# First rows of a graph network made on chip, a one-pass router and a split last tile, in a fused tower on one Trainium2 core

## The chip, the cores and the metric

The kernel runs on one core of one Trainium2 chip. The metric is the device time of one execution in microseconds (us). A core has five engines with an instruction queue each: TensorE (PE in the profile; PEld are its weight loads), VectorE (DVE), ScalarE (ACT), GpSimd (POOL) and SyncE (SP), which here only issues transfers (DMAs). They meet through semaphores alone.

## The reference

x has the shape (32, 64, 75, 3): 2048 frames with 75 vertices and 3 channels. Three blocks follow.

```python
# 1: three graph layers (3 -> 128 -> 128 -> 64 channels), relu on the first two
x = jnp.einsum('btvc,co->btvo', x, W)
x = jnp.einsum('uv,btvo->btuo', A, x)
x = (x + b - m) * (g * jax.lax.rsqrt(v + EPS)) + be
# then the mean over the vertices: one token of 64 channels for each frame
# 2: a mixer (short convolution, running sum, gates) and an MLP with gelu, layer norms in front
# 3: causal attention (4 heads), then a mixture of experts:
#    8 experts, a router takes the best 2 of each token,
#    out = h + sum over experts of gate * (silu(f @ w1) * (f @ w3)) @ w2
```

## The kernel before, in words

**Layers and steps.** The graph layers run in 171 steps of 12 frames (SF). One iteration of TensorE's `tile` does layer 0 of step s+2, the mix with A of step s+1 (`mix`) and layer 1 of step s (`layer1`). Layer 0 multiplies the 21 rows of `gxr` (A times x, in three bf16 parts of which six products are kept, and three rows for the shifts) with the weights `w0_b`; ReLU of one half is on ScalarE, of the other on VectorE (L1382). ScalarE copies the mixed values (`gh`), VectorE takes the low part (`gl`, L1377), layer 1 adds three one-pass products. GpSimd weighs the result (L1151), VectorE sums it (L1402). Five rounds of 8 steps run in a hardware loop, the rest is unrolled.

**Where the rows come from.** For each group of 96 frames (8 steps), `gx_sums` multiplies x with A into bank 7 of PSUM, ScalarE and VectorE split the sums into three bf16 parts (`gx_parts`), SyncE stores them to DRAM and loads them back, spread into rows of `gxr` (`load_rows`), in halves of 48 frames. For the first group this is a chain of its own, since nothing else is there to do: TensorE is kept running with matmuls on zeros (`keep_running`, counts in `WARM`). `buf_g`, which holds `gxr`, is first filled with ones by GpSimd (L1143).

**The head.** The queues at the start are written out by hand. VectorE computes the inverse root of layer 0's variance, the three parts of the first sums, then the scaled and split weights `w0_b` (L1338 to L1348), then the same for the other two layers (`rsqrt`, `bn_shift`, `last_layer_weights`). GpSimd clears some tiles and then signals `h2_free` and `h2_ready`, which layer 1 of step 0 waits for. Layer 0 of step 0 waits for `rows_loaded[0]`.

**Tokens in groups.** The 16 tiles of 128 tokens go through blocks 2 and 3 in four groups of four tiles, in pieces that are put beside the steps: tables (`FIRST_GROUP` to `LAST`) name for each piece the step at which each engine does it. Groups 1 and 3 use bank 7 (`bank_of`), the one that `gx_sums` writes at every eighth step. The router (`router`, L754) multiplies the tokens with 8 columns in float32.

**Experts.** 88 blocks (8 chunks of two tiles, 11 hidden blocks each): `up` makes the hidden values (L869, L870), ScalarE and VectorE gate them (L980, L1397), `down` multiplies with w2 (L884) into bank 4 or 5, one for each tile of the chunk. VectorE weighs all experts of a tile with its gates (`weigh`, L1692), GpSimd adds them up (`expert_sum`). The down products of the last four blocks are done at the very end, first for tile 14, then for tile 15; then tile 14 is summed on GpSimd (L1283) and stored by ScalarE's queue, tile 15 on VectorE (L1709, L1712) and stored by SyncE.

## Time and profile before

| | |
|---|---|
| median of 3 runs | 843.99 us (843.82 to 844.12) |
| profiled execution | 844.2 us, span of the trace 842.4 us |
| TensorE (PE) busy | 827.7 us |
| VectorE (DVE) busy | 654.2 us |
| ScalarE (ACT) busy | 565.8 us |
| GpSimd (POOL) busy | 477.6 us |
| chain that ended last, by engine | PE 87%, DVE 7%, ACT 3%, issue 1%, DMA 1% |

An engine that is busy for nearly the whole span sets the time; what the others do matters only where that engine waits for them. The chain of waits is followed back from the last instruction, at each step to what released it. A matmul's duration in the timeline contains its way through the array, so the distance between two starts is what one costs in a row of them.

### The profile page before, as it was taken

The page shows a single profiled execution, that of the slowest core. Times are in us where ns is not written, and L with a number is a line of the kernel's source. Part 1 is how long each engine was busy: PE and PEld are TensorE (multiplying, and loading weights), DVE is VectorE, ACT ScalarE, POOL GpSimd, SP SyncE. Part 2 cuts the span into 40 slices and gives each one's busy share as a digit, 9 for nine tenths or more (in the row PEclk, how much of TensorE's full clock was granted, in tenths as well). Part 3 has the DMA queues.
Part 4 walks back from the last instruction along what each step waited for, and adds up shares of the span by engine and source line. Part 5 has one row for each costly group of instructions (what it writes and reads, how often), then busy time and mean ns, then how long its engine had stood idle before and what let it go on. Part 6 is the DMA issues. An engine that isn't in the chain of part 4 may idle for free.

```text
span 842.4 us, 17522 instructions
## 1 busy us (share of the span) xinstructions
PE 827.7 (98%) x6732; PEld 784.2 (93%) x6732; DVE 654.2 (78%) x1123; ACT 565.8 (67%) x941; POOL 477.6 (57%) x723
## 2 busy tenths in 40 slices
PE   8999999999999999999999999999999999999997
PEld 8999999999999999999999999889999998899897
DVE  6777777877889778788889778688876978876566
ACT  2676776786786866776786676667766677645643
POOL 2556565567857566457655748556566754464233
PEclk9999999999999999999999999999999999999999
DMA  5101100100100101001010010010100100000000
GB/s 190 60 2 23 23 6 17 23 10 16 24 4 21 21 4 25 12 12 25 1 24 18 7 23 13 13 19 5 24 12 14 23 1 14 2 4 4 8 4 10
DMA packets 25285, 16.00 MB, mean 19 GB/s; under 512 B 22387, under 2 KB 24037, under 8 KB 24960
## 3 DMA queue, kind: packets, MB, share of 16 engines
q1 hardware_dynamic: 24974, 14.90, 7.4%
q8 instruction: 45, 0.74, 0.4%
q14 instruction: 24, 0.20, 0.1%
q10 hardware_dynamic: 242, 0.16, 0.1%
HBM read 11.68 MB, written 3.38 MB: 18 GB/s over the span
## 4 chain that ended last, share of the span: by engine, by line
PE 87%; DVE 7%; ACT 3%; issue 1%; DMA 1%; SPq 0%; DVEq 0%
PE ps L506 40%; PE ps L492 9%; PE ps L515 8%; PE ps L516 7%; PE ps L517 7%; PE ps L884 4%; PE ps L869 2%; PE ps L870 1%; PE ps L481 1%; DVE buf_r L1377 1%; PE ps L661 1%; PE ps L700 1%; PE ps L640 1%; PE ps L648 1%; DVE buf L1692 1%
## 5 line engine op out<-in xcount | busy, mean ns | idle before, releaser
L1151 POOL TENSOR_TENSOR buf<-buf,mean_a 128x300 f32<-128x300 f32 x510 | 382.5, 778 | 278.7 <-ACT buf L933 274.0
L506 PE MATMUL ps<-gcn_sb,buf 113*128 113x150 f32 x2736 | 388.9, 294 | 1.2 <-DVE buf_r L1377 1.0
L506 PEld LDWEIGHTS ps<-gcn_sb,buf 113*128 113x128 f32 x2736 | 358.9, 189 | 2.1 <-DVE buf_r L1377 1.6
L923 ACT ACTIVATE buf_r<-ps 128x450 fp32r<-128x450 f32 x342 | 185.5, 547 | 107.3 <-PE ps L506 107.3
L1377 DVE TENSOR_TENSOR buf_r<-ps,buf_r 128x450 fp32r<-128x450 f32 x342 | 209.2, 623 | 56.0 <-ACT buf_r L923 54.8
L933 ACT ACTIVATE buf<-ps,c,bn_t 128x900 f32<-128x900 f32 x171 | 188.3, 1101 | 87.7 <-PE ps L517 86.6
L1402 DVE TENSOR_REDUCE buf<-buf 128x12 f32<-128x900 f32 (+1 forms) x171 | 184.6, 1079 | 1.1 <-POOL buf L1151 0.9
L1382 DVE TENSOR_SCALAR buf<-ps 113x512 f32<-113x512 f32 x171 | 117.8, 689 | 84.4 <-PE ps L492 82.9
L515 PE MATMUL ps<-buf_r,w1g_h 128*128 128x450 f32 x342 | 144.0, 421 | 0.3 <-ACT buf L933 0.2
L517 PE MATMUL ps<-buf_r,w1g_l 128*128 128x450 f32 x342 | 125.7, 367 | 0.0
L516 PE MATMUL ps<-buf_r,w1g_h 128*128 128x450 f32 x342 | 125.6, 367 | 0.0
L492 PEld LDWEIGHTS ps<-w_b,buf_g 128*113 128x113 bf16 x1368 | 99.2, 131 | 15.2 <-issue 3.2
L927 ACT ACTIVATE buf<-ps 113x512 f32<-113x512 f32 x171 | 100.7, 589 | 14.2 <-PE ps L492 13.7
L492 PE MATMUL ps<-w_b,buf_g 128*113 128x128 bf16 x1368 | 104.7, 219 | 1.4 <-DMA buf_g<-gx_rows 0.7
L517 PEld LDWEIGHTS ps<-buf_r,w1g_l 128*128 128x128 f32 x342 | 64.3, 188 | 6.0
L515 PEld LDWEIGHTS ps<-buf_r,w1g_h 128*128 128x128 f32 x342 | 64.3, 188 | 4.0 <-ACT buf L933 1.4
L516 PEld LDWEIGHTS ps<-buf_r,w1g_h 128*128 128x128 f32 x342 | 65.2, 191 | 2.9
L980 ACT ACTIVATE buf<-ps 128x256 f32<-128x256 f32 (+1 forms) x88 | 32.5, 385 | 44.3 <-PE ps L870 43.1
L1397 DVE TENSOR_TENSOR buf_g<-buf,ps 128x256 f32<-128x256 f32 (+1 forms) x88 | 34.3, 416 | 29.4 <-ACT buf L980 29.0
L869 PE MATMUL ps<-f_r,w_h 128*128 128x256 f32 (+1 forms) x176 | 51.1, 317 | 1.3 <-DVE buf_g L1397 1.3
L884 PE MATMUL ps<-moe_sb,buf_g 128*128 128x128 f32 (+2 forms) x352 | 50.7, 272 | 1.5 <-DVE buf L1692 0.9
L884 PEld LDWEIGHTS ps<-moe_sb,buf_g 128*128 128x128 f32 (+1 forms) x352 | 45.5, 190 | 2.7 <-DVE buf L1692 1.2
(181 smaller groups left out, 636.9 us busy)
## 6 DMA issues: line engine op xcount, KB each, us to landing
buf_g<-gx_rows SPq DMA_DIRECT2D x43, 63.3 KB
gx_rows<-gx_parts SPq DMA_DIRECT2D x21, 126.6 KB, 3.7
moe_sb<-moe SPq DMA_DIRECT2D x1, 2064.0 KB, 13.2
x_tile<-x SPq DMA_DIRECT2D x21, 84.4 KB, 3.6
buf_g<-gx_rows SPq DMA_DIRECT2D x42, 42.2 KB
tail_sb<-tail SPq DMA_DIRECT2D x1, 1397.5 KB, 8.5
buf_g<-gx_rows SPq DMA_DIRECT2D x43, 21.1 KB
gcn_sb<-gcn SPq DMA_DIRECT2D x1, 574.0 KB, 4.1
```

The source lines that it names most:

```text
L492: mm = pe.matmul(ps[0:BR, 2 * b // BLOCKS, b % (BLOCKS // 2) * C1:(b % (BLOCKS // 2) + 1) * C1], gxr[:, half, at:at + BR], w0_b[:], start= ...
L506: mm = pe.matmul(g_ps[:, v, at:at + 2 * V], h1[:, par, b, :], g("mix", BR)[:, b % 2 * 2 * V:(b % 2 + 1) * 2 * V], start=(k == 0), stop=(k ...
L515: pe.matmul(h2_ps[:, v, :], w1g_h[:], gh[:, par, cols], start=True, stop=False)
L516: pe.matmul(h2_ps[:, v, :], w1g_h[:], gl[:, par, cols], start=False, stop=False)
L517: mm = pe.matmul(h2_ps[:, v, :], w1g_l[:], gh[:, par, cols], start=False, stop=True)
L884: mm = pe.matmul(ps[:, tile_bank(n), e * C:(e + ne) * C], hh[0:rows, b, t * P:(t + 1) * P], m("w2", rows)[:, b * 2 * C:(b * 2 + ne) * C], ...
L923: act.activation(gh[:, par, v * HALF:(v + 1) * HALF], g_ps[:, v, :], ACT.Copy).then_inc(g_high, 1)
L933: act.activation(split(h2[:, par, :], 2), h2_ps, ACT.Relu, bias=c1[:, 0:1], scale=bn_t[:, 1, C1:C1 + 1]).then_inc(h2_ready, 1)
L1151: a = pool.tensor_tensor(split(h2w[:, par, :], SF)[:, cols, :], split(h2[:, par, :], SF)[:, cols, :], mean_a[:].rearrange("p (a v) -> p a ...
L1377: dve.tensor_tensor(gl[:, par, cols], g_ps[:, v, :], gh[:, par, cols].bitcast(F32), ALU.subtract).then_inc(g_ready, 1)
L1382: dve.tensor_scalar(h1[:, par, BLOCKS // 2:, :].rearrange("v k c -> v (k c)"), h1_ps[:, 1, :], 0.0, None, ALU.max).then_inc(h1_ready[1], 1)
L1402: dve.tensor_reduce(sums[:, col], split(h2w[:, par, :], SF), AX.X, ALU.add).then_inc(h2w_free, 1)
```

## The change

**Step 0 on chip.** 216 columns `x_first` are added to the first load: the first 12 frames of x, each channel repeated for the six products. 12 matmuls with A put the 18 rows of step 0 straight into PSUM (24 passes); ScalarE rounds them (`x0_high`), VectorE forms the parts that each row needs with factors in `x_part`. So layer 0 of step 0 waits for `x0_ready` and `w0_ready`, and the loads of the first half leave its 12 frames out (`skip`). The zero matmuls go from 22, 50, 64, 12 to 22, 38, 8. They stand ahead of the sums, ahead of layer 0 of step 0 and behind the mean.

**Order at the head.** Layer 0 of step 1 is done before mix 0. `w0_b` is computed on GpSimd in 14 operations, its scratch moved into `h2w`; a part of the last layer's weights goes to GpSimd too, behind `bn1_ready` and ahead of its token for layer 1. The mean and the rest of the constants are computed behind the ReLUs of steps 0 and 1 on VectorE. The fill with ones is split: 1200 columns on GpSimd, 2400 on VectorE.

**Router.** Its weights are split into two fp32r parts (`router_w`, 16 columns), the tokens are taken as fp32r, and VectorE adds the two results.

**Table.** In the second group the fold of the keys and what follows it, up to the scores of the first half, are one step later.

**Last two tiles.** The last four down blocks go to banks 6 and 7. Experts 0 to 5 of tiles 14 and 15 can so be weighed and added before the last products end: tile 14 with scaled copies on ScalarE and additions on GpSimd, tile 15 with multiply-adds on VectorE.

```diff
-WARM = (22, 50, 64, 12)
+WARM = (22, 38, 8)
...
+EARLY_EXPERTS = 6
...
-    rotate_1=86, fold=88, keys_a=89, keys_b=89, make_values=90, copy_values=91, scores_0=91, mask_0=94,
+    rotate_1=86, fold=89, keys_a=90, keys_b=90, make_values=91, copy_values=92, scores_0=92, mask_0=94,
...
-        def load_rows(engine, part, half):
+        def load_rows(engine, part, half, skip=0):
 
             n, row = 3 - part, (0, 3, 5)[part] * CIN
-            engine.dma_start(gxr[row:row + n * CIN, half, :],
-                             gx_rows[part:part + 1, :, half * GF // 2:(half + 1) * GF // 2, :]
-                             .rearrange("p c f v -> p c (f v)").to_broadcast([n, CIN, GF // 2 * V])
+            engine.dma_start(gxr[row:row + n * CIN, half, skip * V:],
+                             gx_rows[part:part + 1, :, half * GF // 2 + skip:(half + 1) * GF // 2, :]
+                             .rearrange("p c f v -> p c (f v)").to_broadcast([n, CIN, (GF // 2 - skip) * V])
...
+                        load_rows(sp, part, half, SF if (j, half) == (0, 0) else 0)
...
+                    if made is not None and b % (BLOCKS // 2) == 0:
+
+                        pe.wait_ge(made, 2 * b // BLOCKS + 1)
...
+            for f in range(SF):
+                half, n = divmod(f, SF // 2)
+                mm = pe.matmul(g_ps[0:X0, half, n * V:(n + 1) * V], g("x_first", V)[:, f * X0:(f + 1) * X0], g("at", V),
+                               start=True, stop=True)
+                if n == SF // 2 - 1:
+                    mm.then_inc(x0_summed, 1)
             keep_running(WARM[1])
+            pe.wait_ge(w0_ready, 1)
+            layer0(0, made=x0_ready)
             pe.wait_ge(gcn_rest_loaded, 16)
-            pe.matmul(ps[:, 0, 0:V], g("mean_v", V), g("a", V), start=True, stop=True).then_inc(mean_summed, 1)
-            pe.wait_ge(w0_ready, 1)
-            pe.wait_ge(first_stored, 16)
+            pe.matmul(ps[:, 5, 0:V], g("mean_v", V), g("a", V), start=True, stop=True).then_inc(mean_summed, 1)
             keep_running(WARM[2])
-            pe.wait_ge(mean_ready, 1)
-            pe.wait_ge(rows_loaded[0], LOADS)
-            layer0(0)
-            keep_running(WARM[3])
             pe.wait_ge(h1_ready[0], 1)
             pe.wait_ge(h1_ready[1], 1)
+            pe.wait_ge(rows_loaded[0], LOADS)
+            layer0(1)
             mix(0)
-            layer0(1)
             pe.wait_ge(w1g_low, 1)
...
+                if g == 0:
+                    pe.wait_ge(router_parts, 2)
                 for k in range(GT):
                     j = g * GT + k
-                    mm = pe.matmul(ps[:, bank_of(g), k * NE:(k + 1) * NE], f_r[:, j * P:(j + 1) * P].bitcast(F32),
-                                   w("router"), start=True, stop=True)
+                    mm = pe.matmul(ps[:, bank_of(g), k * 2 * NE:(k + 1) * 2 * NE], f_r[:, j * P:(j + 1) * P],
+                                   router_w[:], start=True, stop=True)
                 mm.then_inc(lg_summed[g % LANES], 1)
...
+                    late = k >= MOE_BLOCKS - LAG
+                    if k == MOE_BLOCKS - LAG and t == 0:
+
+                        pe.wait_ge(lg_ready[(NG - 1) % LANES], (NG - 1) // LANES + 1)
+                    bank = late_bank(n) if late else tile_bank(n)
+                    mm = pe.matmul(ps[:, bank, e * C:(e + ne) * C], hh[0:rows, b, t * P:(t + 1) * P],
+                                   m("w2", rows)[:, b * 2 * C:(b * 2 + ne) * C],
+                                   start=b == 0 or k == MOE_BLOCKS - LAG,
+                                   stop=b == NHB - 1 or k == MOE_BLOCKS - LAG - 1, skip_group_check=True)
                 if b == NHB - 1:
                     mm.then_inc(eo_summed, 1)
+                if k == MOE_BLOCKS - LAG - 1:
+                    mm.then_inc(early_summed, 1)
...
+            for half in range(2):
+                act.wait_ge(x0_summed, half + 1)
+                act.activation(x0_high[:, half, :], g_ps[0:X0, half, :], ACT.Copy).then_inc(x0_cast, 1)
...
+            j = TILES - 2
+            act.wait_ge(early_summed, 1)
+            act.wait_ge(out_ready, CHUNKS - 1)
+            for e in range(EARLY_EXPERTS):
+                act.activation(eo[:, 0, e * C:(e + 1) * C], ps[:, tile_bank(j), e * C:(e + 1) * C], ACT.Copy,
+                               scale=gate[:, j, e:e + 1]).then_inc(tile_gated, 1)
+            act.wait_ge(eo_summed, CHUNKS)
+            for e in range(EARLY_EXPERTS - 1, NE):
+                act.activation(eo[:, 1, e * C:(e + 1) * C], ps[:, late_bank(j), e * C:(e + 1) * C], ACT.Copy,
+                               scale=gate[:, j, e:e + 1]).then_inc(tile_gated, 1)
...
-            pool.memset(w0_b[:], 0.0).then_inc(pad_rows, 1)
-            pool.memset(buf_g[:], TWO_ONES).then_inc(ones_ready, 1)
+            pool.memset(w0_b[:], 0.0)
+            pool.memset(buf_g[:, 0:1200], TWO_ONES).then_inc(ones_ready, 1)
             pool.wait_ge(gcn_loaded, 16)
-            pool.tensor_tensor(w0s[:], g("w0", XR), g("w0_less", XR), ALU.subtract).then_inc(w0_moved, 1)
+            e, t, s = bn_e[0:XR, 0:C1], bn_t[0:XR, 0, 0:C1], bn_t[0:XR, 1, 0:C1]
+            part, high, left = g("part", XR), w0_p[:, 0, :], w0_t[:, 0, :]
+            link(pool.tensor_tensor(w0s[:], g("w0", XR), g("w0_less", XR), ALU.subtract))
+            link(pool.tensor_tensor(w0s[:], w0s[:], g("bn0", XR)[:, 0:C1], ALU.mult))
+            pool.wait_ge(guess_ready, 1)
+            link(pool.tensor_tensor(s, t, t, ALU.mult))
+            link(pool.tensor_tensor(s, s, e, ALU.mult))
+            link(pool.tensor_scalar(s, s, -0.5, 1.5, ALU.mult, ALU.add))
+            link(pool.tensor_tensor(s, s, t, ALU.mult))
+            link(pool.tensor_tensor(w0s[:], w0s[:], s, ALU.mult))
+            link(pool.tensor_tensor(w0s[:], w0s[:], g("w0_more", XR), ALU.add))
+            link(pool.tensor_copy(high, w0s[:]))
+            link(pool.tensor_tensor(left, high, part[:, 0:1].to_broadcast([XR, C1]), ALU.mult))
+            link(pool.tensor_tensor(left, left, w0s[:], ALU.add))
+            link(pool.tensor_copy(w0_p[:, 1, :], left))
+            link(pool.tensor_tensor(w0_t[:, 1, :], w0_p[:, 1, :], part[:, 1:2].to_broadcast([XR, C1]), ALU.mult))
+            pool.tensor_tensor(w0_b[0:XR, :], w0_t[:, 1, :], left, ALU.add).then_inc(w0_ready, 1)
 
             def weigh(par):
 
...
+            s2, c2_of, bn2 = bn_t[:, 1, C1 + 1:], c2[:, 0, :], g("bn2")
+            pool.wait_ge(bn1_ready, 1)
+            link(pool.tensor_tensor(s2, s2, bn2[:, 0:C], ALU.mult))
+            link(pool.tensor_tensor(c2_of, bn2[:, 2 * C:3 * C], bn2[:, 3 * C:4 * C], ALU.subtract))
+            link(pool.tensor_tensor(c2_of, c2_of, s2, ALU.mult))
+            link(pool.tensor_tensor(c2_of, c2_of, bn2[:, 4 * C:5 * C], ALU.add))
+            pool.tensor_tensor(w2s[:, 0, :], g("w2"), s2, ALU.mult).then_inc(w2_scaled, 1)
...
+            acc, late = eo[:, 0, 0:3 * C], eo[:, 1, (EARLY_EXPERTS - 1) * C:]
+            h, out_row = h_tok[:, TILES - 2, :], y_tok[:, TILES - 2, :]
+            pool.wait_ge(tile_gated, EARLY_EXPERTS)
+            link(pool.tensor_tensor(acc, acc, eo[:, 0, 3 * C:6 * C], ALU.add))
+            link(pool.tensor_tensor(acc[:, 0:C], acc[:, 0:C], h, ALU.add))
+            pool.wait_ge(tile_gated, EARLY_EXPERTS + 3)
+            link(pool.tensor_tensor(acc, acc, late, ALU.add))
+            link(pool.tensor_tensor(acc[:, 0:C], acc[:, 0:C], acc[:, C:2 * C], ALU.add))
+            pool.tensor_tensor(out_row, acc[:, 0:C], acc[:, 2 * C:3 * C], ALU.add).then_inc(out_ready, 1)
...
+            dve.memset(buf_g[:, 1200:], TWO_ONES).then_inc(ones_ready, 1)
...
+            x_part = g("x_part", X0)
+            for half in range(2):
+                dve.wait_ge(x0_cast, half + 1)
+                dve.scalar_tensor_tensor(out=x0_left[:, half, :], in0=x0_high[:, half, :], scalar=x_part[:, 0:1],
+                                         in1=g_ps[0:X0, half, :], op0=ALU.mult, op1=ALU.add).then_inc(x0_less, 1)
+                dve.wait_ge(x0_less, 2 * half + 1)
+                dve.tensor_copy(x0_high[:, half, :], x0_left[:, half, :]).then_inc(x0_less, 1)
+                dve.wait_ge(x0_less, 2 * half + 2)
+                dve.wait_ge(ones_ready, 2)
+                dve.scalar_tensor_tensor(out=gxr[0:X0, 0, half * HALF:(half + 1) * HALF], in0=x0_high[:, half, :],
+                                         scalar=x_part[:, 1:2], in1=x0_left[:, half, :],
+                                         op0=ALU.mult, op1=ALU.add).then_inc(x0_ready, 1)
...
+            h1_relu(0, 0)
+            rsqrt(bn_e[:, C1:], bn_t[:, 0, C1:], bn_t[:, 1, C1:])
+            h1_relu(1, 1)
+            bn_shift(s1, c1[:], bn1, 1).then_inc(bn1_ready, 1)
+            dve.wait_ge(mean_summed, 1)
+            dve.tensor_copy(mean_a[:], ps[:, 5, 0:V]).then_inc(mean_ready, 1)
+            dve.wait_ge(w1g_high, 1)
+            dve.tensor_tensor(w1g_l[:], g("w1"), w1g_h[:].bitcast(F32), ALU.subtract).then_inc(w1g_low, 1)
+            dve.nop().then_inc(h2w_free, 2)
+            g_low_part(0, 0)
+            h1_relu(2, 0)
+            last_layer_means()
+            g_low_part(1, 1)
+            h1_relu(3, 1)
+            g_low_part(2, 0)
...
+                parts = ps[:, bank_of(g), 0:GT * 2 * NE].rearrange("p (j a e) -> p j e a", a=2, e=NE)
                 dve.wait_ge(lg_summed[g % LANES], g // LANES + 1)
-                link(dve.tensor_reduce(largest, logits, AX.X, ALU.max))
-                dve.tensor_tensor(l, logits, bcast(largest, NE), ALU.subtract).then_inc(lg_ready[g % LANES], 1)
+                link(dve.tensor_reduce(l, parts, AX.X, ALU.add))
+                link(dve.tensor_reduce(largest, l, AX.X, ALU.max))
...
+            j = TILES - 1
+            row = d_tok[:, j, :]
             dve.wait_ge(resid_ready, NG)
-            dve.tensor_tensor(y_tok[:, TILES - 1, :], eo[:, 1, 0:C], h_tok[:, TILES - 1, :], ALU.add).then_inc(last_ready, 1)
+            dve.wait_ge(early_summed, 1)
+            for e in range(EARLY_EXPERTS):
+                link(dve.scalar_tensor_tensor(out=row, in0=ps[:, tile_bank(j), e * C:(e + 1) * C], scalar=gate[:, j, e:e + 1],
+                                              in1=row if e else h_tok[:, j, :], op0=ALU.mult, op1=ALU.add))
+            dve.wait_ge(eo_summed, CHUNKS + 1)
+            for e in range(EARLY_EXPERTS - 1, NE - 1):
+                link(dve.scalar_tensor_tensor(out=row, in0=ps[:, late_bank(j), e * C:(e + 1) * C], scalar=gate[:, j, e:e + 1],
+                                              in1=row, op0=ALU.mult, op1=ALU.add))
+            dve.scalar_tensor_tensor(out=y_tok[:, j, :], in0=ps[:, late_bank(j), (NE - 1) * C:], scalar=gate[:, j, NE - 1:NE],
+                                     in1=row, op0=ALU.mult, op1=ALU.add).then_inc(last_ready, 1)
```

## Rows read from the trace of the kernel before

**Rows 1.** The page, busy time of the engines: us, share, instructions.

```profile
PE 827.7 (98%) x6732; PEld 784.2 (93%) x6732; DVE 654.2 (78%) x1123; ACT 565.8 (67%) x941; POOL 477.6 (57%) x723
```

**Rows 2.** TensorE's waits over the span: line, releaser, total us, times, longest.

```profile
PE ps L669 <- ACT gx_full L914: 0.9, 1, 0.9
```

**Rows 3.** The chain of waits, 0 to 40 us: start us, us, what.

```profile
6.27 2.87 DMA gx_rows<-gx_parts
...
10.02 3.66 DMA buf_g<-gx_rows
...
27.23 0.45 PE ps L492 x8
27.67 2.11 PE ps L506 x16
```

**Rows 4.** Timeline, 0 to 9 us: start us, us, engine, line, operation, [idle before].

```profile
1.01 3.10 POOL L1143 MEMSET buf_g<- 128x3600 f32 x1
...
3.39 0.79 DVE L1334 TENSOR_SCALAR bn_e<-gcn_sb 21x128 f32<-21x128 f32 x1 [3.39 <-DMA gcn_sb<-gcn]
...
4.15 0.45 POOL L1145 TENSOR_TENSOR w0s<-gcn_sb 21x128 f32<-21x128 f32 x1
4.21 0.94 DVE L1335 RECIPROCAL bn_t<-bn_e 21x128 f32<-21x128 f32 x1
4.29 4.15 PE L523 MATMUL ps<-idle 128*128 128x128 bf16 x50
4.53 0.36 ACT L947 ACTIVATE gx_parts<-ps 96x225 bf16<-96x225 f32 x1 [1.60 <-PE ps L481]
...
5.19 0.31 ACT L941 ACTIVATE bn_t<-bn_t 21x128 f32<-21x128 f32 x1 [0.30 <-DVE bn_t L1335]
```

**Rows 5.** Timeline, 9 to 22 us.

```profile
9.32 3.75 PE L523 MATMUL ps<-idle 128*128 128x128 bf16 x64 [0.65 <-DVE w_b L1348]
...
10.97 0.13 POOL L1249 MEMSET xc_pad<- 128x32 f32 x1 [6.37 <-DVE w1g_l L1357]
...
11.54 0.16 DVE L1325 TENSOR_TENSOR bn_t<-bn_t,gcn_sb 128x1 f32<-128x1 f32 x1
...
12.12 0.16 DVE L1328 TENSOR_TENSOR c<-c,gcn_sb 128x1 f32<-128x1 f32 x1
12.14 0.36 POOL L1255 MEMSET vb<- 64x32 f32 x2
...
13.81 0.63 PE L492 MATMUL ps<-w_b,buf_g 128*113 128x128 bf16 x8 [0.75 <-DMA buf_g<-gx_rows]
...
14.48 0.69 DVE L1382 TENSOR_SCALAR buf<-ps 113x512 f32<-113x512 f32 x1 [2.20 <-PE ps L492]
...
16.63 0.23 DVE L1368 SCALAR_TENSOR_TENSOR w2s<-w2m,w2s 128x64 f32<-128x64 f32 x1
...
21.43 0.47 PE L515 MATMUL ps<-buf_r,w1g_h 128*128 128x450 f32 x1
```

**Rows 6.** Groups by line and shape, GpSimd: count, busy us, mean ns.

```profile
L1283 POOL TENSOR_TENSOR buf<-buf 128x256 f32<-128x256 f32 x1 | 0.7, 722 | 3.6 <-DVE buf L1692 3.6
...
L1283 POOL TENSOR_TENSOR buf<-buf 128x64 f32<-128x64 f32 x1 | 0.4, 379 | 0.1
```

**Rows 7.** The chain of waits, 427.5 to 430 us, the router's passes.

```profile
428.16 0.79 PE ps L754 x8
```

**Rows 8.** Timeline of the tail, 829.8 to 843 us.

```profile
835.71 2.41 PE L884 MATMUL ps<-moe_sb,buf_g 128*128 128x128 f32 x20
...
836.33 0.42 DVE L1397 TENSOR_TENSOR buf_g<-buf,ps 80x256 f32<-80x256 f32 x1 [0.50 <-ACT buf L980]
...
839.83 0.32 POOL L1285 TENSOR_TENSOR y_tok<-buf,h_tok 128x64 f32<-128x64 f32 x1
...
840.52 0.35 SPq L469 DMA_DIRECT2D out<-y_tok  x1
```

**Rows 9.** Windows of 0.2 us: us, busy of each engine, then granted clock (PEclk).

```profile
839.60:839.80 0.20, 0.00 (x0) 0.00 (x0) 0.19 (x1) 0.00 (x0) 0.15 (x1) 0.59 0.00 0
```

113 lines of the change are left out of this document (42 added, 71 removed).

## The prediction

> **What bounds the kernel now.** I read the page's busy times first: TensorE is busy for 827.7 of 842.4 us [rows 1], so nothing but matmul work, idle time of TensorE, the head before its steady flow and the tail after its last matmul can move the time. Work taken from VectorE, ScalarE or GpSimd inside the steady flow is worth nothing. Then TensorE's own waits: they are few, and one of them belongs to a line that the change moves, 0.9 us at the fold of the keys, until ScalarE has copied the group sums out of bank 7 [rows 2]. Then the chain of waits at the head, and the timeline there: the reader is to see that the chain runs through no matmul until 13.81. It goes through the scale of layer 0, the three parts of the sums, their store to DRAM (2.87 us) and their load back as rows (3.66 us) [rows 3], and TensorE, kept running on zeros, waits for that load. Last the timeline of the tail: 2.4 us pass between TensorE's last matmul and the issue of the last output transfer [rows 8].
>
> The profiled execution took 844.2 us with a span of 842.4, 1.8 us around it; the median of the three timed ones is 843.99, 0.2 lower. I sum against 844.2 and take 0.2 off at the end.
>
> **The head: what the new order saves.** Before, the first row matmul starts at 13.81 and layer 1 of step 0 at 21.43 [rows 5]: 7.62 us. Between them stand layer 0 of steps 0, 1 and 2 and the mixes of steps 0 and 1, and the pauses in which ReLUs and copies are waited for. After, layer 0 of step 0 needs no loaded row: it runs on rows made on chip while the load is under way. Behind the landing stand only layer 0 of steps 1 and 2 and two mixes, 2 x 0.45 + 2 x 2.11 = 5.12 us at the steady price [rows 3]. That is 2.5 us less, if the landing stays where it is, if step 0's ReLUs are done by then, and if what follows keeps up. These three in turn.
>
> **Landing.** Two things pull at it. The memset of 3600 columns on GpSimd took 3.10 us, from 1.01 to 4.11, and VectorE's first operation, 21x128, took 0.79 us from 3.39 to 4.18, ending just behind it [rows 4]; an operation of 128x64 took 0.23 [rows 5], so this one should take about 0.3. The change leaves 1200 columns on GpSimd (about 1.0 us) and gives 2400 to VectorE, 2400/3600 x 3.10 = 2.1 us if VectorE is as fast as GpSimd, done by 3.4 even at 2.7 us; so the first operation can end 0.5 us earlier. The reciprocal behind it (0.94) ended at 5.15, while ScalarE's cast ended at 4.89 [rows 4]: at most 0.26 us of that reaches the store. Against it, the first load grows by 216 columns on 75 rows (65 KB), the sums wait for it and the scale's load is queued behind it, and GpSimd's new work can hold up VectorE: 0 to 0.5 us. The row loads of the first half shrink to 36 of 48 frames in each row, which is worth 0 to 0.9 us of 3.66 (a quarter if it were all transfer; but the store, with half the bytes, took 2.87, so size counts for little: I take 0.1). I take 13.7 for the first matmul behind the landing, 13.2 to 14.2 as bounds. The page "SBUF — State Buffer" of the Trainium skill, section "Who interferes with whom", says that VectorE in its two-port mode and GpSimd hold the shared ports by turns and the second one blocks fully: by that rule the trace agrees (0.79 us, ending 0.07 behind the memset); and GpSimd's first subtraction, released by the same load as VectorE's first operation, could cost that one its 0.45 us again; by the one the store starts 0.26 us earlier, by the other as before.
>
> **Step 0's rows and weights.** The 24 small passes of x_first replace 12 zero matmuls in front; at the 0.13 us of a mix pass of twice their columns [rows 3] from 4.3 on, they end near 7.5. ScalarE casts two halves of 18x450, VectorE does three operations for each, 6 x about 0.6 us: ready near 10.0. VectorE does these behind the third part, so the store doesn't wait for them. The slower branch is w0_b, which moves from VectorE to GpSimd: 14 operations of 21x128, of which 12 stand behind the first guess, and that ends at 5.50 [rows 4]. At the 0.45 us of the one such row, plus 0.045 between two linked ones, they take 12 x 0.495 = 5.9: w0_b is ready at 11.4 (at the 0.3 us of VectorE it would be 9.6; at the 0.72 us of a 128x256 addition on GpSimd [rows 6] 14.7). Layer 0 of step 0 then runs at 11.4 and its ReLUs end 0.67 + 0.69 us later [rows 5], at 12.8, 0.8 us ahead of the landing. Cover exists, and it is thin: above 0.52 us an operation it is gone and every further 0.1 us costs 1.2 us.
>
> **What follows the landing.** VectorE: ReLU of step 1 from 14.4 to 15.1, four operations of the shift of bn1 (0.74 us as at 11.54 [rows 5], for all four) to 15.8, the mean copy and the low part of w1 to 16.3, then the low part of step 0's first half to 16.95. TensorE has done layer 0 of step 1, mix 0 and layer 0 of step 2 at 13.7 + 3.0 = 16.7, and mix 1 needs that low part: 0.25 us lost. The wait for bn1_ready that is added on GpSimd holds more: behind it stand five linked operations of 128x64 (0.38 us [rows 6] and 0.045 each, 2.1 us), then the memsets, 10.97 to 12.50 [rows 5], 1.5 us, and only then the token that layer 1 of step 0 waits for: 15.8 + 2.1 + 1.5 = 19.4. TensorE itself would be ready at 16.95 + 2.11 = 19.1. So GpSimd is late next, and layer 1 starts at 19.4 in place of 21.43. **Head: 2.0 us gained**; 0.9 with landing and GpSimd at their late ends, 2.6 at their early ones.
>
> **Router.** Each group had 4 float32 products, each in two passes: 8 passes take 0.79 us of the chain [rows 7]. One-pass fp32r needs 4, each with a weight load of the same 128 columns and 16 moving columns in place of 8: 4 x 0.10 (half) to 4 x 0.13, what a pass of 150 columns takes in the mix (2.11/16 [rows 3]). Four groups save 4 x 0.27 to 4 x 0.40; all of it is TensorE's own time. I take 4 x 0.35, **1.4 us.** The new VectorE reduction (about 0.2 us for each group) and the two 8-column operations that split the router's weights lie beside matmuls; in the last group the logits are out long before a gate is used. If that cover were gone it would cost 4 x 0.2.
>
> **Fold.** The group that writes bank 7 folds its keys at step 89 instead of 88, and step 88 is one that puts group sums into bank 7. The 0.9 us wait [rows 2] falls away; keys, values and scores go one step later, in the same order among themselves, and the mask that reads the scores still comes two steps behind them, so I see nothing new that is waited for. **0.9 us**, 0 if another wait takes its place.
>
> **Tail.** The last 20 down passes run from 835.71 to 838.12, and the last transfer is issued at 840.52, behind VectorE's final addition and 1.9 us before the span ends; GpSimd's last addition ends at 840.15 [rows 8]. After, the last tile is summed on VectorE: six products of experts 0 to 5 from bank 5 behind the last hidden product (836.75 [rows 8]), 6 x 0.26 (0.23 us [rows 5] and 0.03 between two) = 1.6 us, to 838.3, then three more: 839.1. The tile before goes over ScalarE: six scaled copies of 128x64 at 0.2 to 0.26 us (its 21x128 took 0.31, its 96x225 0.36 [rows 4]) from 836.35 to about 837.7; GpSimd then adds 192 columns (between 0.38 and 0.72 us, say 0.6 [rows 6]) and 64 (0.38), waits for the three late copies, and adds 192, 64 and 64: 0.6 + 0.4 + 0.6 + 0.4 + 0.4 with the links is 2.4 us, to 840.1, at best 839.7. The slower branch is thus no longer VectorE at 840.5 but GpSimd at 840.0: **0.5 us**, 0.2 to 0.8; VectorE's 1.4 us would be the whole only if GpSimd's chain were that fast too. The new wait of TensorE for the last logits is met long before.
>
> Sum: 2.0 + 1.4 + 0.9 + 0.5 = 4.8 us. 844.2 - 4.8 = 839.4, and 0.2 lower for the median: **839.2 us**. Own range 837.9 to 840.7.
>
> **Rivals.**
> (a) The clock falls back in the head. TensorE's zeros now end near 9.6, layer 0 of step 0 comes at 11.4, and 8 zeros behind the mean are all until 13.7: two pauses of together 3 us, where before they were 0.65 and 0.75. At the end of the run the granted clock was 0.59 in the mean of 839.6 to 839.8, so it fell in this stretch from 2.4 to 1.2 GHz, with the last matmul at 838.1 [rows 8, 9]: 1.5 us of idling was enough once. After such a fall the passes behind the landing, 5.1 us, cost up to twice as much until it rises again; at the start the 50 zeros from 4.29 took 4.15 us, 83 ns each, against 59 ns for the 64 later [rows 4, 5], so several us of work pass before it rises. Some 1.7 us lost, though part lies in the time that TensorE waits anyway: 840.9. For it speaks the pause; against it that each pause is short and has work behind it.
> (b) The landing comes later or step 0 is not ready, and the head gives nothing: 2.0 us dearer, 841.2. For it speak the larger first load and the thin cover above.
> (c) Slower than before: the weights on GpSimd. The place is w0_b's twelve linked operations. Layer 1 of step 0 starts 0.67 + 0.69 + 5.12 = 6.5 us after layer 0 of step 0, if that is last. The other three parts bring 2.8, so it decides at a start of 21.43 + 2.8 - 6.5 = 17.7, which is (17.7 - 5.5)/12 = 1.02 us an operation; at 1.2 us the time is 846.2. Rows speak against it: 0.45 us for this shape.
> (d) Router and fold give nothing (another wait takes the place; the one-pass product costs what two did): 2.3 us dearer, 841.5. Against it speaks that TensorE has almost no idle time into which the saving could go.
>
> **How the numbers follow.** Forecast 0.58, (a) 0.20, (b) 0.10, (d) 0.07, (c) 0.02, several of them together 0.03 (842.5 to 844). The range runs from 837.7, where landing, router and tail all come out at their early ends, to 841.4. A measurement of this kernel tells 0.2%, 1.7 us, from no change; faster by that means below 842.3: 0.93; within it 0.05; slower 0.02.
>
> **What would show it.** Right: the first layer 0 at 10.5 to 12.3, the second near 13.7, layer 1 near 19.4 with GpSimd's memsets just before it; 4 router passes in a group instead of 8; no wait of the fold for the group sums; the last GpSimd addition ending after VectorE's. Wrong: a granted clock below 1.00 before 25 us, or zeros and mixes at double length; row loads landing after 14.2; layer 0 of step 0 behind 12.3; a new wait of TensorE in steps 88 to 98. If the head came out dearer than before, the sum fails there and not in the steady flow.

## The result and the profile after

The changed kernel takes 838.45 us (median; 838.32 to 838.79), the kernel before 844.09 in the same rounds: a ratio of 0.9934, with a 95% interval of 0.9921 to 0.9947. That is 5.6 us less; 4.8 were forecast. The profiled execution took 838.45 us with a span of 836.2, so the span fell by 6.2 us while the time around it grew from 1.8 to 2.25. That growth is not the head's, the router's or the table's alone (1.84, 1.82 and 1.82 in the runs of each alone) nor the tail's (2.19 with the tail as before); it comes where head, router and table stand together, and its cause stays open.

The page of the changed kernel, busy time and share of each engine, with its instructions, to be held against [rows 1]:

```profile
PE 824.2 (99%) x6660; PEld 781.2 (93%) x6660; DVE 655.7 (78%) x1123; ACT 569.1 (68%) x953; POOL 484.1 (58%) x742
```

TensorE has lost 3.5 us of work and the span 6.2 us: the rest was idle time. The head in the timeline of the changed kernel, against [rows 4] and [rows 5] (start us, us, engine, line, operation, count, idle before):

```profile
3.73 0.21 DVE L1401 TENSOR_SCALAR bn_e<-gcn_sb 21x128 f32<-21x128 f32 x1 [0.38 <-DMA gcn_sb<-gcn]
...
7.84 4.18 PE L539 MATMUL ps<-idle 128*128 128x128 bf16 x38
...
9.96 0.76 DVE L1413 SCALAR_TENSOR_TENSOR buf_g<-buf,gcn_sb 18x450 bf16<-18x450 bf16 x1
...
11.41 0.44 POOL L1211 TENSOR_TENSOR w_b<-buf 21x128 bf16<-21x128 f32 x1
...
11.91 0.66 PE L508 MATMUL ps<-w_b,buf_g 128*113 128x128 bf16 x8
...
12.63 0.61 PE L539 MATMUL ps<-idle 128*128 128x128 bf16 x8
...
13.66 0.63 PE L508 MATMUL ps<-w_b,buf_g 128*113 128x128 bf16 x8 [0.41 <-DMA buf_g<-gx_rows]
...
18.93 0.36 POOL L1321 MEMSET vb<- 64x32 f32 x2
...
19.48 0.48 PE L531 MATMUL ps<-buf_r,w1g_h 128*128 128x450 f32 x1 [0.40 <-POOLq L1324]
```

Step 0's layer 0 now runs at 11.91, ahead of the landing; the second one starts at 13.66, where the first stood at 13.81 before. Layer 1 of step 0 starts at 19.48 instead of 21.43, and its wait names GpSimd's queue (L1324, the token), right behind the memset that ends at 19.29.

The landing hardly moved, but what leads to it did. The store and the load of the rows in the chain of waits, against [rows 3]:

```profile
6.72 2.83 DMA gx_rows<-gx_parts
...
10.43 3.09 DMA buf_g<-gx_rows
```

The store is issued 0.45 us later than before. ScalarE's cast of the sums ends 0.30 us later (5.19 and 4.89), as the sums start at 3.58 and not at 3.31, behind the larger first load; and the operation of VectorE that makes the third part takes longer now that GpSimd's chain for the weights runs beside it. Before and after:

```profile
5.86 0.39 DVE L1312 TENSOR_TENSOR gx_parts<-gx_rest,gx_parts 96x225 bf16<-96x225 f32 x1
...
6.09 0.61 DVE L1381 TENSOR_TENSOR gx_parts<-gx_rest,gx_parts 96x225 bf16<-96x225 f32 x1
```

The load, with 36 of 48 frames, is 0.57 us shorter. The traces of the runs below bear out both: with the head of before the store is issued at 6.27 to 6.28 and the load takes 3.56 to 3.79 us, with the changed head 6.51 to 6.87 and 2.88 to 3.10. The landing itself differs from execution to execution: the matmul behind it starts at 13.53 to 14.01 with the head of before and at 13.32 to 14.03 with the changed one.

The chain of waits at the first router, against [rows 7], and the tail in the timeline, against [rows 8]:

```profile
425.86 0.34 PE ps L775 x4
```

```profile
829.79 2.41 PE L910 MATMUL ps<-moe_sb,buf_g 128*128 128x128 f32 x20
...
830.44 1.34 ACT L1172 ACTIVATE buf<-ps,moe_sb 128x64 f32<-128x64 f32 x6
...
831.86 0.59 POOL L1349 TENSOR_TENSOR buf<-buf 128x192 f32<-128x192 f32 x1 [3.30 <-ACT buf L1172]
...
833.29 0.28 DVE L1785 SCALAR_TENSOR_TENSOR y_tok<-ps,moe_sb,d_tok 128x64 f32<-128x64 f32 x1
...
833.60 0.35 SPq L482 DMA_DIRECT2D out<-y_tok  x1
834.00 0.32 POOL L1354 TENSOR_TENSOR y_tok<-buf 128x64 f32<-128x64 f32 x1
834.35 0.39 ACTq L1179 DMA_DIRECT2D out<-y_tok  x1
```

Four passes take 0.34 us where eight took 0.79. In the tail VectorE is done at 833.57, but GpSimd's branch ends at 834.32 and its transfer is now the last one out.

**Where the time went.** ScalarE copies the group sums once in eight steps, so these copies are landmarks that stand in both traces. The start of the first is 1.94 us earlier (23.98 and 22.04), the thirteenth 2.30 (412.11 and 409.81), the fourteenth, behind the first router, 2.76 (445.90 and 443.14). At step 88 and at the copy behind it:

```profile
545.52 0.34 ACT L914 ACTIVATE gx_full<-ps 96x225 f32<-96x225 f32 x1
```

in the timeline of before, and in that of the changed kernel

```profile
542.70 0.34 ACT L943 ACTIVATE gx_full<-ps 96x225 f32<-96x225 f32 x1
```

are 2.82 us apart; one round later, at 584.32 and 579.81, 4.51. The last 20 down passes start 5.92 us earlier (835.71 and 829.79). So: head 1.95, steady steps up to the first router 0.36, four routers 4 x 0.45, the fold 1.69, together 5.80, and 0.12 in small shifts; the tail adds 0.28 in the span. That is 6.2 us in the span; the time around it gives back 0.45, which leaves the 5.75 us between the two profiled executions (844.2 and 838.45). The experiments take these one by one.

### The profile page after: what moved, and what is told of

Same layout as the page of the kernel before. It is cut to its first block, busy times and chain, and to the rows that moved or that the text cites. A ratio compares the mean times of both kernels' runs of the same rounds, so it can differ in the third digit from the quotient of the medians.

```text
span 836.2 us, 17410 instructions
## 1 busy us (share of the span) xinstructions
PE 824.2 (99%) x6660; PEld 781.2 (93%) x6660; DVE 655.7 (78%) x1123; ACT 569.1 (68%) x953; POOL 484.1 (58%) x742
## 4 chain that ended last, share of the span: by engine, by line
PE 87%; DVE 7%; ACT 3%; issue 1%; DMA 1%; POOL 1%; SPq 0%; POOLq 0%; DVEq 0%
PE ps L522 40%; PE ps L508 9%; PE ps L531 8%; PE ps L532 8%; PE ps L533 8%; PE ps L910 3%; PE ps L890 2%; PE ps L891 1%; PE ps L494 1%; DVE buf_r L1433 1%; PE ps L680 1%; PE ps L719 1%; PE ps L659 1%; PE ps L667 1%; DVE buf L1760 1%
## 5 line engine op out<-in xcount | busy, mean ns | idle before, releaser
L531 PE MATMUL ps<-buf_r,w1g_h 128*128 128x450 f32 x342 | 142.9, 418 | 0.5 <-POOLq L1324 0.4
L531 PEld LDWEIGHTS ps<-buf_r,w1g_h 128*128 128x128 f32 x342 | 64.4, 188 | 4.7 <-ACT buf L962 1.0
```

What stands on the lines that cost most here:

```text
L531: pe.matmul(h2_ps[:, v, :], w1g_h[:], gh[:, par, cols], start=True, stop=False)
```

## Experiments

The kernel before was run again with each set; its median lay between 844.09 and 844.23 us.

### The table alone

```diff
-    rotate_1=86, fold=88, keys_a=89, keys_b=89, make_values=90, copy_values=91, scores_0=91, mask_0=94,
+    rotate_1=86, fold=89, keys_a=90, keys_b=90, make_values=91, copy_values=92, scores_0=92, mask_0=94,
```

> The kernel before with the second group's fold, keys, values and first scores one step later, and nothing else. My prediction put this at 0.9 us, the one wait of the fold for the group sums. The trace of the changed kernel lets me read 1.7 us between the same two group-sum copies (545.5 to 584.3 before, 542.7 to 579.8 after). Theory A: the table alone gives 1.7 us (0.94 the wait, 0.4 the wait of layer 1 for a ScalarE that is held by the key blocks, the rest weight loads that stand in the open behind a wait), so about 842.4 us. Rival B: the table gives 0.9 us (843.2) and the rest came with the earlier start of the head, by another alignment.

Measured: 842.38 us against 844.11, 1.7 us less (ratio 0.9979, 0.9969 to 0.9989). Between the copies at step 88 and 96 lie 37.12 us (545.25 to 582.37), against 38.80 before and 37.11 in the changed kernel. Theory A's time holds and B falls: the table alone is worth the 1.7 us. The timeline of TensorE before, at the fold (weight loads and some rows left out), shows the two waits:

```profile
545.91 1.13 PE L669 MATMUL ps<-buf_ff,tail_sb 128*128 128x256 f32 x4 [0.94 <-ACT gx_full L914]
...
551.11 2.27 PE L506 MATMUL ps<-gcn_sb,buf 113*128 113x150 f32 x16
...
553.54 0.47 PE L515 MATMUL ps<-buf_r,w1g_h 128*128 128x450 f32 x1 [0.15 <-ACT buf L933]
```

and in the changed kernel nothing is waited for in this stretch:

```profile
545.77 1.03 PE L688 MATMUL ps<-buf_ff,tail_sb 128*128 128x256 f32 x4
...
550.44 1.05 PE L611 MATMUL ps<-w2s,buf 128*128 128x128 f32 x8
...
551.78 2.27 PE L522 MATMUL ps<-gcn_sb,buf 113*128 113x150 f32 x16
553.79 0.47 PE L531 MATMUL ps<-buf_r,w1g_h 128*128 128x450 f32 x1
```

The mix that starts at 551.11 is followed by layer 1 after 2.43 us, where 2.01 is usual (551.78 to 553.79): 0.42 us in which layer 1 waits for a ScalarE that had been held for 2.42 us by the four key blocks (from 550.08). One step later the same key blocks fall into the stretch in which the third group's last layer (L611, about 0.9 us) gives ScalarE that time. That is 0.94 + 0.42 of 1.69; of the rest, 0.2 us may be weight loads that stand in the open behind a wait (L669 takes 1.13 us against 1.03, L592 1.16 against 1.05), and 0.1 us is not placed. That the key blocks cause the 0.42 is read from the order in these rows; no run moves them alone.

### The router alone

The edits of `router`, `router_logits` and the two operations that split the weights, in the kernel before:

```diff
-                    mm = pe.matmul(ps[:, bank_of(g), k * NE:(k + 1) * NE], f_r[:, j * P:(j + 1) * P].bitcast(F32),
-                                   w("router"), start=True, stop=True)
+                    mm = pe.matmul(ps[:, bank_of(g), k * 2 * NE:(k + 1) * 2 * NE], f_r[:, j * P:(j + 1) * P],
+                                   router_w[:], start=True, stop=True)
```

> The kernel before with the one-pass router and nothing else. Theory A: 4 passes of about 0.085 us in place of 8 of 0.10 for each of four groups, 4 x 0.45 = 1.8 us less, about 842.3 us, and the steady steps ahead of the first router keep their length (30.86 us for eight steps). Rival B: it gives my forecast of 1.4 us (842.7) and the rest of what the changed kernel won is elsewhere. Rival C: the tile that it adds moves other tiles and shortens the steady steps too, 30.81 us for eight.

Measured: 842.31 us, 1.8 us less (ratio 0.9978, 0.9968 to 0.9988). Around the first router, 412.04 to 445.40, it takes 33.36 us against 33.79 before. Eight steady steps still take 30.85 us (23.91 to 178.17 is five rounds). Theory A holds.

### The head alone

The changed kernel with router, table and tail put back.

> The changed kernel with router, table and tail as before, so that the head alone is changed. Theory A: layer 1 of step 0 starts at 19.4 to 19.5 us and the time is 844.1 - 2.0 = 842.1. Rival B: the shorter steady steps of the changed kernel (0.05 us less for eight steps, some 0.35 us up to the first router) belong to the head, through its phase or its tiles: then 841.8, and eight steps take 30.81 us. If neither, the shortening belongs to the router's tile.

Measured: 841.51 us, 2.6 us less (ratio 0.9971, 0.9960 to 0.9983). The first copy of group sums starts at 22.12 us and the sixth at 176.16: 30.81 us a round, where the kernel before takes 30.85 (23.98 to 178.25). So the shorter steps come with the head, as rival B says; the 0.36 us up to the first router are part of it. In this trace the last 20 down passes start at 833.33, 2.38 us earlier than before. The three parts alone save 1.7, 1.8 and 2.6 us, 6.1 together, and the changed kernel with its new tail saves 5.6: the difference is about the 0.45 us by which the time around the span is longer there and not in these three.

### The head with the tail as before

The changed kernel with the last four blocks back in banks 4 and 5, and `weigh` and the sums of the last two tiles as they were:

```diff
-                    bank = late_bank(n) if late else tile_bank(n)
-                    mm = pe.matmul(ps[:, bank, e * C:(e + ne) * C], hh[0:rows, b, t * P:(t + 1) * P],
+                    mm = pe.matmul(ps[:, tile_bank(n), e * C:(e + ne) * C], hh[0:rows, b, t * P:(t + 1) * P],
...
-                if left == NHB - 1 and 0 <= c < CHUNKS - 1:
+                if left == NHB - 1 and c >= 0:
```

> The changed kernel with the last two tiles weighed and summed as before, and nothing else undone. My prediction gave the new tail 0.5 us, VectorE's branch alone 1.4; the trace shows 0.28 us in the span from the first of the last 20 down passes to the end. Theory A: GpSimd's branch sets the end, so the tail is worth 0.2 to 0.5 us and this kernel takes 838.7 to 839.0 us. Rival B: the tail gives nothing or costs, since the time around the span also grew: 838.5 or below.

Measured: 838.47 us, the same as the changed kernel's 838.45; the span is 836.4 against 836.2. Its tail in the timeline:

```profile
829.76 2.41 PE L905 MATMUL ps<-moe_sb,buf_g 128*128 128x128 f32 x20
...
834.23 0.39 ACTq L1161 DMA_DIRECT2D out<-y_tok  x1
...
834.57 0.35 SPq L482 DMA_DIRECT2D out<-y_tok  x1
```

The last transfer is issued at 834.57 here and at 834.35 in the changed kernel; tile 14's own is issued later in the changed kernel (834.35) than here (834.23). The new tail shortens VectorE's branch by 1.0 us and leaves GpSimd's where it was, so 0.2 us is all that the span can gain, and the timed runs show nothing. The time is rival B's; what sets the end in the changed kernel is what theory A named.

### The token first

```diff
             pool.nop().then_inc(h2_free, 2)
             pool.nop().then_inc(h2_ready, 1)
+            s2, c2_of, bn2 = bn_t[:, 1, C1 + 1:], c2[:, 0, :], g("bn2")
+            pool.wait_ge(bn1_ready, 1)
+            link(pool.tensor_tensor(s2, s2, bn2[:, 0:C], ALU.mult))
...
-            last_layer_means()
             g_low_part(1, 1)
+            last_layer_means()
```

The five operations on 128x64, with the wait for bn1_ready ahead of them, stand behind the token in this kernel; they stood ahead of the memsets.

> The changed kernel with GpSimd's five operations on the last layer's constants put behind its two tokens (h2_free, h2_ready) instead of ahead of its memsets, and VectorE's means behind the second low part. My prediction named GpSimd's chain as what layer 1 of step 0 waits for. Theory A: the token comes some 2 us earlier, layer 1 of step 0 starts when the mix of step 1 ends, 19.1 us instead of 19.48, and the time falls by 0.3 to 0.4 us, to about 838.1. Rival B: VectorE's low part of the second mix or the means become late, layer 1 or the third mix waits for them, and nothing is gained.

Measured: 837.73 us (837.49 to 837.80), 0.7 us below the changed kernel. The head in its timeline:

```profile
17.38 0.36 POOL L1314 MEMSET vb<- 64x32 f32 x2
...
18.82 0.47 PE L531 MATMUL ps<-buf_r,w1g_h 128*128 128x450 f32 x1
```

Layer 1 starts at 18.82, with no wait, where it started at 19.48. So GpSimd's chain was what ended last, as the prediction said, but what stood behind it was 0.66 us away and not 0.3: TensorE had lost only 0.04 us to the low part of the first half (mix 1 started at 16.81 in both), where I had reckoned 0.25. The kernel of this run has both moves, so what each is worth alone stays open; but the token's last memset ends at 17.74 here, 1.1 us ahead of layer 1.

### Without the zeros

```diff
-WARM = (22, 38, 8)
+WARM = (22, 0, 0)
```

> The changed kernel with zero matmuls 22, 0, 0 in place of 22, 38, 8: TensorE idles from about 7.9 us until the weights are ready. In the changed kernel the 38 zeros take 110 ns each, twice the 56 ns of the last zeros of before, although the granted clock reads 1.00; they end at the very moment at which the first layer 0 starts. Theory A: the array is at 1.2 GHz until some work has gone through it, so without zeros the mixes behind the landing run at up to twice 2.11 us and the time rises by 1.5 to 4 us, to 840 to 842.5. Rival B: the zeros do nothing but delay the first layer 0, which then starts some tenths of a us earlier; no loss, 838.3 to 838.6.

Measured: 839.58 us (839.28 to 840.25), 1.1 us above the changed kernel. Its timeline:

```profile
11.78 1.11 PE L508 MATMUL ps<-w_b,buf_g 128*113 128x128 bf16 x8 [3.98 <-POOL w_b L1211]
...
14.03 1.07 PE L508 MATMUL ps<-w_b,buf_g 128*113 128x128 bf16 x8 [0.69 <-DMA buf_g<-gx_rows]
...
14.90 4.12 PE L522 MATMUL ps<-gcn_sb,buf 113*128 113x150 f32 x16
...
19.30 2.31 PE L522 MATMUL ps<-gcn_sb,buf 113*128 113x150 f32 x16
```

TensorE idles for 3.98 us. It had not sped up before, and behind the pause it still works at half speed: the first mix takes 4.12 us, the second 2.31. The first mix alone is 1.85 us longer, the second layer 0 takes 1.07 us for 0.63, and the landing came 0.37 us later in this execution, so the second mix starts 2.49 us later than in the changed kernel (19.30 and 16.81). Layer 1 starts 1.86 later (21.34 and 19.48), since the token was what held it there. The profiled execution took 840.25 us, 1.8 above the changed kernel's, which fits these 1.86; it is the slowest of the four, and the medians differ by 1.1, a little below theory A's band. That the rise and the landing come at other moments in the other executions would explain it, but only this one was profiled. The granted clock doesn't show any of this. The windows of this kernel (us, busy time and instructions of PE, PEld, DVE, ACT and POOL, then the granted clock, DMA share and GB/s):

```profile
8.00:14.00 6.00, 1.55 (x10) 1.35 (x11) 4.29 (x10) 1.42 (x4) 3.28 (x7) 1.00 0.26 45
14.00:20.00 6.00, 5.97 (x38) 6.00 (x39) 2.81 (x11) 2.09 (x4) 2.94 (x10) 1.00 0.92 341
```

It reads 1.00 while the mix takes nearly twice its time.

### All ones on GpSimd

```diff
-            pool.memset(buf_g[:, 0:1200], TWO_ONES).then_inc(ones_ready, 1)
+            pool.memset(buf_g[:], TWO_ONES).then_inc(ones_ready, 2)
...
-            dve.memset(buf_g[:, 1200:], TWO_ONES).then_inc(ones_ready, 1)
```

> The changed kernel with the whole fill with ones on GpSimd again, 3600 columns in 3.1 us. Theory A (the shared ports, the second one blocks): VectorE's first 21x128 operation, 0.21 us in the changed kernel, ends just behind the memset again, at 4.2 us, and the reciprocal at 5.15; the store starts some 0.1 to 0.3 us later and the second layer 0 with it, 838.6. Rival B: that operation's 0.79 us was a cost of a first instruction on VectorE; it is then slow again in any case, with an end that has nothing to do with that of the memset.

Measured: 838.55 us, 0.1 us more than the changed kernel, within what can be told apart. Its timeline:

```profile
1.01 3.10 POOL L1193 MEMSET buf_g<- 128x3600 f32 x1
...
3.63 0.55 DVE L1400 TENSOR_SCALAR bn_e<-gcn_sb 21x128 f32<-21x128 f32 x1 [3.63 <-DMA gcn_sb<-gcn]
```

VectorE's first operation started 0.24 us later than in the kernel before (3.39) and yet ended at the same moment, 4.18, 0.07 behind the memset; with the fill split it took 0.21 us. So it was held by GpSimd's memset, and not by being the first. The second layer 0 starts at 13.77 against 13.66, less than this start differs between executions; ScalarE's cast, which the chain of waits runs through, ends at about 5.2 in both. The Trainium skill states in "SBUF — State Buffer", section "Who interferes with whom", that of VectorE in a two-port mode and GpSimd the first to issue holds the shared ports for its whole instruction and the other one blocks; by that rule, the trace agrees.

### The weights late

```diff
             link(pool.tensor_tensor(w0s[:], w0s[:], g("w0_more", XR), ALU.add))
+            for _ in range(4):
+                link(pool.tensor_copy(s, t))
```

> The changed kernel with four more linked copies of 21x128 in GpSimd's chain for the weights, so that w0_b comes some 2.2 us later (14.0 us instead of 11.85). My rival (c) said that beyond the cover each us of this chain costs a us. The cover left is the time between the ReLUs of step 0 (13.3) and the landing (13.53). Theory A: the time rises by 2.2 - 0.3 = 1.9 us to 840.4. Rival B: what layer 1 waits for behind the landing absorbs a part (the GpSimd chain of constants starts from the ReLU of step 1 and moves along), and TensorE's pause before the first layer 0 lets the clock fall: more than 2.5 us.

Measured: 839.50 us, 1.05 us above the changed kernel. The four copies took 1.66 us, but w0_b was ready at 13.23, only 1.38 us later:

```profile
12.79 0.44 POOL L1213 TENSOR_TENSOR w_b<-buf 21x128 bf16<-21x128 f32 x1
...
13.29 0.66 PE L508 MATMUL ps<-w_b,buf_g 128*113 128x128 bf16 x8 [1.26 <-POOL w_b L1213]
...
14.77 0.63 PE L508 MATMUL ps<-w_b,buf_g 128*113 128x128 bf16 x8
...
20.59 0.47 PE L531 MATMUL ps<-buf_r,w1g_h 128*128 128x450 f32 x1 [0.40 <-POOLq L1326]
```

The second layer 0 came at 14.77 instead of 13.66 (1.11) and layer 1 at 20.59 instead of 19.48 (1.11). In the changed kernel the ReLUs of step 0 end at 13.29 and the rows land at 13.53, a cover of 0.24 us; of the 1.38 us 1.11 arrive, so beyond the cover nearly all of a delay of GpSimd's chain is paid, as theory A says. Its 1.9 us were for a delay of 2.2 that the copies didn't reach. The pause of 1.26 us ahead of the first layer 0 cost no speed: it took 0.66 us as before.

This run also shows why the chain is dearer than one operation of it. The rounding of the second part, in the changed kernel beside VectorE's operations on 18x450, and here, pushed behind them:

```profile
10.30 0.57 POOL L1209 CAST buf<-buf 21x128 bf16<-21x128 f32 x1
...
11.96 0.28 POOL L1211 CAST buf<-buf 21x128 bf16<-21x128 f32 x1
```

The same operation takes half the time when VectorE has nothing to do beside it.

### The addresses alone

```diff
         gcn_sb = sb("gcn_sb", [P, GCN_N])
+        pad_sb = sb("pad_sb", [P, 218])
...
-        w0_p = sb("w0_p", [XR, 2, C1], BF16)
-        w0_t = sb("w0_t", [XR, C1])
-        w0s = sb("w0s", [XR, C1])
+        w0s, w0_t = h2w[0:XR, 0, 0:C1], h2w[0:XR, 0, C1:2 * C1]
+        w0_p = h2w[0:XR, 1, 0:C1].bitcast(BF16).rearrange("v (a c) -> v a c", a=2)
```

> The kernel before with its tiles at the addresses that they have in the changed kernel and nothing else: an unused tile of 872 bytes behind gcn_sb, and the three tiles of the first weights laid into h2w. In all kernels with the changed head eight steady steps take 30.81 us, in the kernel before and in those with its head 30.86, with nothing waited for in either. Theory A: the matmuls read their operands from other addresses, and these give the shorter steps; eight steps take 30.81 us here and the time is 0.3 us below the kernel before, 843.8. Rival B: it is the phase or the instruction stream of the head; eight steps take 30.86 us and the time stays at 844.1.

Measured: 843.93 us against 844.09, ratio 0.9998 (0.9988 to 1.0007): no difference that can be told. Five rounds take 154.17 us here (24.18 to 178.35), 154.27 before, 154.03 in the changed kernel. The five rounds are as reproducible as this: 154.26 to 154.27 us in the three traces with the head and the addresses of before, 154.03 to 154.04 in six with the changed head. So 0.10 of the 0.24 us comes with the addresses and the rest doesn't; neither theory holds as it stands, and the cause of the 0.36 us stays open.

### Both improvements

The kernel with the token first, and in the tail:

```diff
-            for e in range(EARLY_EXPERTS):
+            for e in (0, 3, 1, 4, 2, 5):
                 act.activation(eo[:, 0, e * C:(e + 1) * C], ps[:, tile_bank(j), e * C:(e + 1) * C], ACT.Copy,
...
-            pool.wait_ge(tile_gated, EARLY_EXPERTS)
-            link(pool.tensor_tensor(acc, acc, eo[:, 0, 3 * C:6 * C], ALU.add))
-            link(pool.tensor_tensor(acc[:, 0:C], acc[:, 0:C], h, ALU.add))
+            pool.wait_ge(tile_gated, 1)
+            link(pool.tensor_tensor(acc[:, 0:C], acc[:, 0:C], h, ALU.add))
+            for e in range(3):
+                pool.wait_ge(tile_gated, 2 * e + 2)
+                link(pool.tensor_tensor(acc[:, e * C:(e + 1) * C], acc[:, e * C:(e + 1) * C],
+                                        eo[:, 0, (e + 3) * C:(e + 4) * C], ALU.add))
```

> The kernel with the token first (837.73 us) and, besides, the tail of tile 14 in another order: ScalarE copies experts 0, 3, 1, 4, 2, 5 and GpSimd adds each pair as it comes, instead of three pairs in one operation behind the sixth copy. Theory A: GpSimd's branch is what ends last in the tail (its transfer is issued 0.74 us behind VectorE's), and this shortens it by 0.4 to 0.5 us, so the span falls by as much, to 837.3 us. Rival B: the end of the run is set by VectorE's transfer or by what follows both; then the time stays at 837.7.

Measured: 837.14 us (837.00 to 837.70), ratio 0.9921 (0.9907 to 0.9935) against the kernel before; 0.6 us below the kernel with the token first and 1.3 below the changed one. Its tail:

```profile
830.18 1.11 POOL L1352 TENSOR_TENSOR buf<-buf 128x64 f32<-128x64 f32 x3
...
831.48 0.59 POOL L1355 TENSOR_TENSOR buf<-buf 128x192 f32<-128x192 f32 x1 [0.18 <-ACT buf L1176]
...
832.55 0.35 SPq L482 DMA_DIRECT2D out<-y_tok  x1
832.89 0.39 ACTq L1179 DMA_DIRECT2D out<-y_tok  x1
```

GpSimd now waits for the late copies instead of being behind them, and the two last transfers are 0.34 us apart in place of 0.75. From the first of the last 20 down passes to GpSimd's last addition it takes 4.12 us (828.74 to 832.86) instead of 4.53. Theory A holds: the branch over GpSimd is what ended last, and its 0.4 us are the tail's. The other 0.2 between the medians are not: in the profiled execution the rows landed 0.34 us earlier than in that of the token first (second layer 0 at 13.32 and 13.66), which nothing in the edit explains.

## Why the prediction was right, and where it missed

The forecast was 839.2 us and the time is 838.45: 5.6 us less, where the sum had 4.8. The mechanisms were mostly the ones named, but the sum comes as close as it does because misses of both signs stand in it: router, fold and steady steps gave about 1.6 us more than forecast, the tail and the time around the span took 0.7 back. By its own steps:

- **Head, 2.0 us.** Measured 1.95 at layer 1 of step 0. Layer 1 was put at 19.4 and came at 19.48, and the token of GpSimd was named as what ends last; moving it showed that. The first matmul behind the landing was put at 13.7 and came at 13.66, and that is partly luck: the store was to start between 0.26 us earlier and 0.5 later and started 0.45 later, at the late end, and the shorter row load, taken at 0.1 us, gave 0.57. The other traces of these two heads start their first copy of group sums at 23.69 to 24.18 us, and at 22.04 to 22.13 us, so an agreement within 0.1 us is closer than one execution can tell. Two more sizes inside were off. The weights on GpSimd took 0.53 us for each linked operation and not 0.495 (12 from 5.53 to 11.85), a part of it for the company of VectorE, so the cover was 0.24 us and not 0.8. And TensorE's own branch would have been ready at 18.82, not 19.1.
- **Zeros.** The step that said that the zeros end near 9.6 and leave two pauses of 3 us failed. In the profiled execution the 38 zeros took 110 ns each, not the 55 that an end near 9.6 needs, and ended at 12.02; no pause opened ahead of the first layer 0. The row for the 64 zeros stood behind a speed-up that this head reaches later. So one of the two signs of being wrong, zeros at double length, did come, and yet nothing was lost: the first layer 0 took 0.66 us and the first mix 2.27, at full speed. Where the array sped up sooner, in the trace of the head alone, the 38 zeros took 3.11 us and a pause of 0.96 us did open, and the matmuls behind it were not slower for it. Rival (a) is right that the zeros matter, as the run without them shows, but not by its mechanism: what is to be feared here is an array that has not yet sped up, and not one that falls back in the pauses, of which none up to 1.26 us slowed what came behind it. Its other sign, a granted clock below 1.00, would never have shown it, since the head without zeros ran a mix in 4.12 us under a granted clock of 1.00.
- **Router, 1.4 us.** A term mis-sized: 1.8 us. A one-pass product with 16 columns costs 0.085 us in a row of four; I had 0.10 to 0.13.
- **Fold, 0.9 us.** The step that failed by most: 1.7 us. I priced the one wait that the list of waits names for the fold, and missed the one that the same pieces cause further on, the key blocks that hold ScalarE ahead of layer 1. It stood in the list as 0.15 us, since the weight loads and the wait share the idle time; the start to start of the mix and layer 1 shows 0.42.
- **Tail, 0.5 us.** 0.2 us in the span, nothing in the timed runs. The mechanism was named (GpSimd's branch, not VectorE's, ends last), but from TensorE's 20 passes to its last addition it takes 4.53 us where I had 4.3, against 4.44 before: a linked operation on GpSimd starts 0.07 to 0.08 us behind the end of the one before it, and not 0.045. VectorE's branch, put at 1.4 us, gained 1.0: its multiply-adds cost 0.31 us each in a row and not 0.26.
- **Not in the sum:** 0.36 us from steady steps that are 0.04 to 0.05 us shorter in eight; their cause is open. Against it, the time around the span was taken as unchanged at 1.8 us and grew to 2.25; that cause is open too.

Rival (b) fell with the landing at 13.66. Rival (c), the weights on GpSimd, is a delay that is paid nearly in full beyond the cover, shown at one point with the late weights; the price stayed at 0.53 us a link, far below the 1.02 at which it decides. Rival (d) fell: both saved more than forecast.

## What to carry to other kernels

The wait in the list (0.9 us) was about half of what moving the piece saved (1.7): follow the piece through every engine that it loads, and compare starts in a usual round with starts in the round that has the piece. When a branch is shortened, look at what is tied with it: here VectorE's 1.0 us in the tail gave nothing, since GpSimd had ended only 0.34 us ahead of it, and reordering GpSimd's additions gave 0.4 us. When a number comes out as forecast, check its parts too: the landing stayed in place because a later store and a shorter load cancelled. Put the token that others wait for ahead of the work that nobody waits for yet.

## What the runs showed of the hardware that I had not expected

- The granted clock read 1.00 over the whole head in every trace, while matmuls on zeros took 110 ns each before the rise and about 56 ns behind it, and a mix took 4.12 us instead of 2.27. The speed of the array at the start has to be read from the distance between matmuls. In the kernel before the distance falls near 6.7 us, in the changed kernel near 12; in other traces with the changed head it falls anywhere from about 9.5 (both improvements) over 10.7 (the tail as before) to 12.5 (the token first). The Trainium skill says in "TensorE: Matmul & The Clock Gate", Part 1, that the throttled state is the default and activity releases it; by that rule, the trace agrees, as every head begins at about 110 ns. At the end of the run the granted clock does move: in the trace of before, from which rival (a) was read, it was down 1.5 us behind the last matmul, but with the addresses alone it still read 1.00 when the span ended, 4 us behind it.
- VectorE and GpSimd slow each other in small operations: GpSimd's rounding of 21x128 takes 0.57 us beside VectorE's work and 0.28 without it, VectorE's 96x225 subtraction 0.61 us beside GpSimd's chain and 0.39 without. A chain priced from one operation that ran alone comes out too cheap.
- Layer 1's matmuls take 417 ns in the mean (the first of three, L531) with the changed head and 421 before (L515), 419 with the addresses alone, over the stretch from 30 to 180 us.
- GpSimd's linked operations of 21x128 cost 0.53 us from start to start and VectorE's 0.31, so a chain that moves between them grows by 0.22 us a link.
